# Second cross attention: folding two pair sums on GpSimd, so that TensorE sums six blocks instead of eight

**Profile.** One profiled execution on the slowest core, in us unless ns is written; L12 is line 12 of the kernel. 1 busy time (PEld: TensorE's weight loads), 2 busy tenths in 40 slices (PEclk: granted clock), 3 DMA queues, 4 the chain that ended last, 5 costly groups with the idle time before them and its releaser, 6 DMA issues. The chain is left out here.

```text
span 828.0 us, 11944 instructions; the slowest of 8 cores (814.2 to 828.0 us)
## 1 busy us (share of the span) xinstructions
PE 758.6 (92%) x4601; PEld 512.0 (62%) x4601; DVE 442.9 (53%) x652; ACT 382.9 (46%) x714; POOL 418.0 (50%) x236
## 2 busy tenths in 40 slices
PE   6999999699999999998999889779899999997994
PEld 4888877554444444445898677446675666654783
DVE  1444442577887888616443223343577676416653
ACT  4423322036666666755552331345333666663651
POOL 3320001157988777882535374554423667782450
PEclk9999999899999999999999999899999999999998
DMA  6999869941234430203550545750899082003530
GB/s 170 290 296 174 183 172 129 243 116 32 61 90 90 91 91 16 87 2 94 173 178 26 165 153 98 160 150 2 191 208 203 14 191 102 2 1 89 155 100 29
DMA packets 56170, 99.77 MB, mean 120 GB/s; under 512 B 6054, under 2 KB 31526, under 8 KB 53030
## 3 DMA queue, kind: packets, MB, share of 16 engines
q1 hardware_dynamic: 56108, 98.95, 47.8%
HBM read 76.45 MB, written 22.28 MB: 119 GB/s over the span
## 5 line engine op out<-in xcount | busy, mean ns | idle before, releaser
L1205 POOL TENSOR_TENSOR attn_pair<-attn_prob 128x768 f32<-128x768 f32 (+1 forms) x98 | 198.7, 2036 | 85.6 <-ACT attn_prob L1457 66.4
L1457 ACT ACTIVATE attn_prob<-attn_ps_t 128x384 f32<-128x384 f32 (+1 forms) x384 | 181.4, 524 | 106.9 <-PE attn_ps_t L1283 103.6
L1543 DVE TENSOR_REDUCE attn_mx<-sums 128x1 f32<-128x1024 f32 x132 | 157.5, 1215 | 54.7 <-PE sums L1234 53.9
L1283 PE MATMUL attn_ps_t<-attn_early_q_st,attn_early_k_st 99*128 99x384 f32 (+1 forms) x512 | 135.3, 355 | 4.1 <-ACT attn_prob L1457 2.8
L1283 PEld LDWEIGHTS attn_ps_t<-attn_early_q_st,attn_early_k_st 99*128 99x128 f32 x512 | 79.2, 188 | 95.5 <-ACT attn_prob L1457 79.9
L1234 PE MATMUL sums<-attn_early_k_st,attn_early_q_st 96*128 96x512 f32 x264 | 82.3, 401 | 1.7 <-DVE attn_mx L1543 1.7
L2032 POOL TENSOR_TENSOR ff_w_lo<-feed_attn,ff_w_hi 128x1024 fp32r<-128x1024 f32 x16 | 41.7, 2611 | 45.4 <-ACT ff_w_hi L1972 45.4
L2012 DVE TENSOR_TENSOR ff_h_lo<-ff_h,ff_h_hi 128x384 fp32r<-128x384 f32 (+1 forms) x32 | 34.2, 1069 | 54.2 <-ACT ff_h L1986 54.1
L283 POOL MEMSET attn_early_k_st<- 3x4096 f32 (+1 forms) x4 | 17.5, 4364 | 86.2 <-DVE ctx_t_lo L796 80.4
L757 ACT ACTIVATE ctx_t_hi<-ctx_ps_y,columns 128x512 fp32r<-128x512 f32 (+1 forms) x36 | 24.4, 679 | 76.1 <-PE ctx_ps_y L699 67.0
L796 DVE SCALAR_TENSOR_TENSOR ctx_t_lo<-ctx_ps_y,columns,ctx_t_hi 128x512 fp32r<-128x512 f32 (+1 forms) x36 | 26.2, 735 | 62.2 <-ACT ctx_t_hi L757 62.2
(11 more groups left out here) (277 smaller groups left out, 1523.0 us busy)
## 6 DMA issues: line engine op xcount, KB each, us to landing
attn_early_k_st<-k_hi SPq DMA_DIRECT2D x64, 256.0 KB, 8.6
k_hi<-ctx_t_hi SPq DMA_DIRECT2D x32, 256.0 KB, 7.5
k_lo<-ctx_t_lo SPq DMA_DIRECT2D x32, 256.0 KB, 8.6
attn_early_k_st<-k_lo SPq DMA_DIRECT2D x32, 256.0 KB, 8.6
feed_attn<-in_L_xattn_W SPq DMA_DIRECT2D x16, 512.0 KB, 6.4
feed_attn<-in_L_xattn_w SPq DMA_DIRECT2D x16, 512.0 KB, 4.8
piece_stage<-in_ctx SPq DMA_DIRECT2D x8, 512.0 KB, 4.1
ctx_x<-in_ctx SPq DMA_DIRECT2D x3, 1024.0 KB, 10.9
```

The lines of the kernel that those rows point to most:

```text
L1205: nc.gpsimd.tensor_tensor(pair[:, pair_slot(n), :], prob[:, slot_of(u, 2 * p), :], prob[:, slot_of(u, 2 * p + 1), :], ALU.add).then_inc(pa ...
L1283: mm = nc.tensor.matmul(to, k_slot(slot)[0:ROWS, g, k * P:(k + 1) * P], q_st[0:ROWS, slot, g * queries:(g + 1) * queries], start=True, sto ...
L1457: nc.scalar.activation(prob[:, slot_of(u, k), j * BANK:(j + 1) * BANK], ps_t[:, j, 0:BANK], ACT.Exp, scale=SCALE).then_inc(exp_done, 1)
L1543: nc.vector.reduce_max(mx[:, u % 2, n:n + 1], tile, AX.X).then_inc(s_done, 1)
```

**Timings so far.**

| part of core 5 | us | PE busy | ACT busy | POOL busy | granted clock |
|---|---|---|---|---|---|
| whole span | 828.0 | 758.6 | 382.9 | 418.0 | 0.979 |
| 680 to 700 (units 1 and 2) | 20.00 | 19.89 | 12.98 | 15.67 | 1.00 |
| 700 to 720 (unit 2 to 3) | 20.00 | 19.38 | 13.34 | 15.63 | 1.00 |
| 720 to 740 (unit 3, the last) | 20.00 | 20.00 | 13.43 | 15.29 | 1.00 |
| 740 to 760 (its end, output product) | 20.00 | 17.57 | 9.61 | 10.70 | 1.00 |

**Task.**

```python
def _mha(q_in, k_in, v_in, qw, qb, kw, kb, vw, vb, ow, ob, mask):
    q = (q_in @ qw + qb).reshape(b, sq, NHEAD, hd).transpose(0, 2, 1, 3)
    k = (k_in @ kw + kb).reshape(b, sk, NHEAD, hd).transpose(0, 2, 1, 3)
    v = (v_in @ vw + vb).reshape(b, sk, NHEAD, hd).transpose(0, 2, 1, 3)
    scores = jnp.einsum('bhqd,bhkd->bhqk', q, k) / jnp.sqrt(jnp.float32(hd))
    attn = jax.nn.softmax(scores, axis=-1)
    out = jnp.einsum('bhqk,bhkd->bhqd', attn, v)
    return out.transpose(0, 2, 1, 3).reshape(b, sq, d) @ ow + ob
...
x = _layernorm(x + _mha(x, x, x, ..., tgt_mask), g1, be1)
x = x + _mha(x, memory, memory, ca_qw, ..., None)
x = _layernorm(x, g2, be2)
x = x + (jax.nn.relu(x @ w1 + b1) @ w2 + b2)
x = _layernorm(x, g3, be3)
```

**Modification.** After the second and the sixth pair of each unit, GpSimd adds the pair before it to it, in place, and raises a new semaphore. The sums that read these pairs (the first and the third of a unit) then multiply one block by ones instead of two, and wait for that semaphore. The other sums, the slots and their waits stay. Only the second cross attention has `fold` set.

```diff
 def attention(nc, const, tag, k_parts, q_parts, values, queries, wo, bias, y, masked=False, ahead=None, probs=8, pairs=4, feed=None,
-              ... values_bias=None):
+              ... values_bias=None, fold=False):
...
+        folded = core.sem("folded")
...
                         nc.gpsimd.tensor_tensor(pair[:, pair_slot(n), :], prob[:, slot_of(u, 2 * p), :],
                                                 prob[:, slot_of(u, 2 * p + 1), :], ALU.add).then_inc(pair_done, 1)
+                        if fold and p % 4 == 1:
+                            pool.wait_ge(pair_done, n + 1)
+                            to = pair[:, pair_slot(n), :]
+                            nc.gpsimd.tensor_tensor(to, to, pair[:, pair_slot(n - 1), :], ALU.add).then_inc(folded, 1)
...
+                elif fold and m % 2 == 0:
+                    pe.wait_ge(folded, (u * PAIRS + 2 * m) // 4 + 1)
                 else:
                     pe.wait_ge(pair_done, u * ADDED + min(2 * m + 2, ADDED))
...
+                elif fold and m % 2 == 0:
+                    blocks = [pair[:, pair_slot(u * PAIRS + 2 * m + 1), :]]
                 else:
                     blocks = [pair[:, pair_slot(u * PAIRS + p), :] for p in (2 * m, 2 * m + 1)]
                 side_by_side(ps_d, [(ones, right) for right in blocks], m == 0, m == SUMS - 1, d_done, joins=bool(side))
...
-                attention(nc, const, f"attn2{tag}", k2, q2, values, OWN, t["ca_ow"], t["ca_ob"], own, probs=4, pairs=3, feed=const["feed"], ...
+                attention(nc, const, f"attn2{tag}", k2, q2, values, OWN, t["ca_ow"], t["ca_ob"], own, probs=4, pairs=3, fold=True, feed=const["feed"], ...
```

More of the change, by code:

```diff
@@ L851, in attention @@
 def attention(nc, const, tag, k_parts, q_parts, values, queries, wo, bias, y, masked=False, ahead=None, probs=8, pairs=4, feed=None,
-              pair_above=False, heads=4, side=None, fill=(), quads=None, vectors=None, keys=None, after=None, ending=None, values_bias=None):
+              pair_above=False, heads=4, side=None, fill=(), quads=None, vectors=None, keys=None, after=None, ending=None, values_bias=None, fold=False):
     k_hi, k_lo = k_parts
@@ L2186, in second_layer_ends @@
                 vectors = NormVectors(nc, shared, f"ff1{tag}_close", t["g2"], t["be2"], rows[0][:, OWN_TILES, :])
-                attention(nc, const, f"attn2{tag}", k2, q2, values, OWN, t["ca_ow"], t["ca_ob"], own, probs=4, pairs=3, feed=const["feed"], vectors=vectors, keys=keys, after=ACT.Sqrt,
+                attention(nc, const, f"attn2{tag}", k2, q2, values, OWN, t["ca_ow"], t["ca_ob"], own, probs=4, pairs=3, fold=True, feed=const["feed"], vectors=vectors, keys=keys, after=ACT.Sqrt,
                           ending=ending, values_bias=const["values_bias"] if ending else None)
```

**After the run.** New time over old: 1.0063, so slower.

The change made the kernel slower: 834.6 us against 828.67 us (medians of 20 runs each), ratio 1.0063 with a 95% interval of 1.0046 to 1.0080. Applied to 828.67 us that is 5.2 us, 3.8 to 6.6. The ratios in this document leave out runs that were disturbed by something outside the kernel, the medians do not.

What follows compares the result with a forecast made beforehand. TensorE was taken to set the pace in the second cross attention; 2.4 us gained by shortened sums and 2.4 us lost at the last unit's end summed to 0.0 us, hence 827.5 us, range 825.2 to 829.8 us.

Steps and rivals of the forecast that it cites:

- the gain of 2.4 us: Second cross attention: shortened sums free TensorE of eight blocks, 4.0 us at most, of which 2.4 us was counted.
- the loss of 2.4 us: End of the last unit: the added GpSimd addition delays the last pair addition and TensorE's last sums by 2.38 us.
- the last fold pushes the last sums back by its own 2.38 us: Last unit: the fold stands between two back-to-back pair additions, delaying the second and TensorE's last sums by 2.38 us.
- the way to a slower end: Folds also delay units 1 and 2, nothing gained; the 2.4 us gap costs clock in the stage behind: about 831 us.
- 0.45 us for both in the first unit and for the first sum of the next two: Gain per shortened sum: about 0.45 us for each of two in unit 0 and the first in units 1 and 2.
- 0.15 us a unit: Gain of the second shortened sum in units 1 and 2, where the fold after the division makes the next pair late.
- the rows that I had read for a sum: Timeline rows before the change, 690.27 to 691.27: a two-block sum held TensorE 1.00 us, so one block about 0.5 us.

**Why the prediction was wrong.**

I had forecast no change, 827.5 us within 825.2 to 829.8, as 2.4 us gained less 2.4 us lost. It came to 834.6 us, ratio 1.0063 (5.2 us), outside the range. Two terms of the sum were mis-sized: the gain of 2.4 us was a loss of 0.2, and the loss of 2.4 us was 4.0, as the sum held nothing for TensorE's clock.

The main cause: in the last unit (a unit is 4 heads in 16 steps of 128 keys) the new addition on GpSimd stands between the last two pair additions, in a queue that already ran without a pause from the division on, and TensorE's last sums wait for the second of them. From the last exponentials to the last rounding of the outputs, the end of the attention, it took 6.65 us before and 10.61 us with the change. With this one addition of eight left out it was 6.65 us again and the stretch from the attention's first exponentials to the end of a core went from 204.66 to 200.58 us (before: 200.69); with this one alone it was 204.44 us.

Point by point:

- **That the last fold pushes the last sums back by its own 2.38 us.** Right: with the wait filled by other matmuls, so that the clock held on seven of eight cores, the end took 9.02 us, 2.37 more than 6.65.
- **What the wait does to the clock.** The sum had nothing for it; it stood only in the way to a slower end, which put about 831 us and the loss of clock in the stage behind. The loss came in the last sums of the attention themselves, and the stage behind took as long as before (75.80 and 75.75 us). On all eight cores of the trace the end took 10.36 us or more, and on core 0 TensorE's granted clock fell to 0.75 around and after waits of 0.76 and 1.67 us, so that sixteen small matmuls took 1.68 to 1.95 us instead of 1.05. Filling the wait with matmuls gave back 1.6 us (10.61 to 9.02). So the term of 2.4 us was 4.0.
- **What a shortened sum brings.** I had 0.45 us for both in the first unit and for the first sum of the next two. TensorE is free 0.43 us sooner, and the next exponentials start 0.44 us sooner; but one step later 0.20 us is lost again, so that 0.22 to 0.24 us stays. The shortened sums alone, with no additions on GpSimd, gained 1.8 us in the attention, about half of the 3.4 us (8 x 0.43) for which the blocks had held TensorE.
- **What the second folds cost in units 1 and 2.** I had seen that the fold after the division makes the next pair late for ScalarE, and still credited 0.15 us a unit. The start of the exponentials, with the change less before, counted from the attention's first (medians of eight cores each):

| unit, step (from 0) | 0, 8 | 0, 9 | 1, 1 | 1, 9 | 2, 3 | 2, 9 | 3, 0 | 3, 3 | 3, 15 |
|---|---|---|---|---|---|---|---|---|---|
| us | -0.44 | -0.24 | -0.47 | -0.69 | -0.68 | -0.92 | +0.66 | +0.33 | +0.18 |

  The second fold of unit 1 brought nothing (-0.69 to -0.68). Up to step 9 of unit 2 the change was 0.92 us ahead, and behind the second fold of that unit it was 0.33 us behind, a loss of 1.25 us: on core 0 TensorE waited 0.77 us for the fold, and the next unit's exponentials started after 2.50 us of idle time on ScalarE instead of 0.92. Before the change ScalarE had already waited 0.87 us for a pair in unit 2, so GpSimd had no slack there; the rows that I had read for a sum were from unit 1, whose last six exponentials started within 10.05 us, where those of unit 2 started within 8.67. With the first folds alone the kernel was 0.7 us ahead at the last step. No run left out the second fold of unit 2 alone, so its 1.25 us rests on this table.

The traces account for 4.0 of the 5.2 us, and 4.0 lies within the interval of the ratio (3.8 to 6.6). The whole-kernel ratios of the experiments, with intervals of 0.3 to 0.55% to either side, are too wide to bear out each single term; those rest on the traces.

**What to carry to other kernels.**

An engine with half of its time idle on average can have none at a unit's end: before work is moved to it, read its queue in every unit, above all in the last one, and look for a row in which another engine already waits for it (here 1.41 us before the change). A block of TensorE's work that is taken away is worth only what the chain through the next engine lets through (about half, here), while the addition ahead of the last result cost its full 2.4 us here, and 1.6 us more through TensorE's clock. The first folds, where GpSimd idled 1.2 to 1.4 us between pairs (before, unit 2), were the part of this change worth keeping: alone they gained 0.7 us in the attention's trace, too little to show in the time of the whole kernel.

**What was not expected of the hardware.**

- The granted clock fell although TensorE never waited longer than 1.67 us: on core 0 of the change the waits were 0.53, 0.76 and 1.67 us between 742 and 747 us, and the clock, 1.00 until 745 us, had a mean of 0.75 in the next 5 us. The kernel before had a wait of 0.51 us there and kept 1.00. With eight filler matmuls in place of the last wait it stayed at 1.00 on core 0, and the end was short on seven cores of eight.
- The moment differs between cores of one execution: with the change, the 8 small matmuls behind the wait for the fold took 0.64 us on core 0 and 1.06 us on core 4, where the clock had already fallen, and the ends ranged from 10.36 to 11.06 us. With the wait filled, the one core whose clock fell there (1.08 us for the same matmuls) was the one with the long end, 10.62 us.
- With a second addition in the same place the clock stayed low for longer: on core 0 its mean was 0.79 and 0.53 in two stretches of 5 us, against 0.75 and 0.91 with one.
- Pair additions of 1024 elements on GpSimd took 2.34 to 2.41 us on all eight cores, before and with the change, and kept their mean of 2379 ns when GpSimd's load rose.
